# A four-layer graph network on one core: the start of layer 1, the first distance turns of layer 2 and the first sums of layer 3 are ordered anew

## The edit

On TensorE the aggregations of chunks 0 and 1 of layer 1 take turns, piece by piece of `first_split`. On ScalarE the table of the root is loaded ahead of the raw copies, the root comes after five copies and not three, and the credit that lets `agg(0, c)` start is given after the last raw copy and not after ScalarE's 8 rows of x. On VectorE the variance is handed to the root ahead of two clears. In layer 2 the inner products of distance turns 0 and 1 are put among the transposes, and their norms are added after `h_columns(5)`. In layer 3 the first sums follow 4 groups behind and not 6, and 10 and not 4 filler matmuls stand ahead of `y_columns(0)`. 

```diff
@@ tensor: agg
-                    if l == 0 and c == 0:
+                    if l == 0 and c < 2:
                         pe.wait_ge(s["first_split"], ...)
...
-            agg(0, 0)
+            for c0, c1 in first_parts:
+                for c in range(2):
+                    agg(0, c, range(c0, c1))
             for l in range(3):
-                if l == 0:
-                    agg(0, 1)
-                    mix(0, 0)
-                else:
-                    mix(l, 0)
+                mix(l, 0)
@@ tensor: layer 2
-            for g in range(1, 6):
+            def inner_products(n):
+                c, g = factor_turns[n]
+                start, width = (c * CH + HF, HF) if is_half(n) else (c * CH, CH)
+                for J in (2 * g, 2 * g + 1):
+                    nc.tensor.matmul(PS[:, 2 * (n % 2) + J % 2, 0:width], T[:, J * P:(J + 1) * P],
+                                     T[:, start:start + width], start=True, stop=False)
+            def add_norms(n):
+                c, g = factor_turns[n]
+                start, width = (c * CH + HF, HF) if is_half(n) else (c * CH, CH)
+                for J in (2 * g, 2 * g + 1):
+                    last = nc.tensor.matmul(PS[:, 2 * (n % 2) + J % 2, 0:width], augS[0:AUG, J * P:(J + 1) * P],
+                                            augM[0:AUG, start:start + width], start=False, stop=True)
+                last.then_inc(s["dist_ready"], 1)
+            h_columns(1)
+            pe.wait_ge(s["aug_copied"], 1)
+            pe.wait_ge(s["bulk_copied"], 1)
+            inner_products(0)
+            h_columns(2)
+            inner_products(1)
+            for g in range(3, 6):
                 h_columns(g)
-            pe.wait_ge(s["aug_copied"], 1)
             pe.wait_ge(s["aug_loaded"], 32)
+            add_norms(0)
+            add_norms(1)
+            h_columns(6)
+            h_columns(7)
             for n, (c, g) in enumerate(factor_turns):
+                if n < 2:
+                    continue
...
-                if n < 2:
-                    h_columns(6 + n)
@@ tensor: layer 3
-            keep_busy(4)
+            keep_busy(10)
...
-            for i in range(NG + 6):
+            for i in range(NG + 4):
...
-                if 0 <= i - 6:
-                    first_sums(i - 6)
+                if 0 <= i - 4:
+                    first_sums(i - 4)
@@ scalar
-            for c in range(3):
+            nc.scalar.preload_act_table_set("sqrt_and_others")
+            for c in range(5):
                 raw_copy(c)
             sqrt("var")
-            for c in range(3, NCH):
+            for c in range(5, NCH):
                 raw_copy(c)
+            act.wait_ge(s["raw_copied"], NCH)
+            act.sem_inc(s["agg_copied"], CREDIT)
...
             act.wait_ge(s["x_rows_act"], 1)
-            act.sem_inc(s["agg_copied"], CREDIT)
@@ vector
             dve.sem_inc(s["stats_done"], 1)
+            ts(S("var"), S("var"), LN_EPS, ALU.add)
+            dve.sem_inc(s["act_asked"], 1)
             V.memset(ones[:, :], 1.0).then_inc(s["ones_back"], 1)
             link(V.memset(hs0[:, :, 3 * F1:HW], 0.0))
-            ts(S("var"), S("var"), LN_EPS, ALU.add)
-            dve.sem_inc(s["act_asked"], 1)
```

More of the change, by code:

```diff
@@ L860, in _ @@
             last.then_inc(s["augT_ready"], 1)
-            for g in range(1, 6):
+            def inner_products(n):
[18 more added lines that the diff above has]
+            for g in range(3, 6):
                 h_columns(g)
-            pe.wait_ge(s["aug_copied"], 1)
             pe.wait_ge(s["aug_loaded"], 32)
+            add_norms(0)
+            add_norms(1)
+            h_columns(6)
+            h_columns(7)
             for n, (c, g) in enumerate(factor_turns):
+                if n < 2:
+                    continue
                 if n < 7:
                     pe.wait_ge(s["bulk_copied"], (1, 1, 2, 2, 2, 2, NCH)[n])
-                if n >= 2:
-                    pe.wait_ge(s["gap_ready"], n - 1)
+                pe.wait_ge(s["gap_ready"], n - 1)
                 start, width = (c * CH + HF, HF) if is_half(n) else (c * CH, CH)
```

## The computation

```python
# layer 0: attention by cosine
P = softmax(beta * (x @ x.T) / (norm2 @ norm2.T + 1e-07) + (1 - adj) * -1e9); f = P @ x
# layer 1: three graph convolutions, widths 20, 20, 128
h = relu(adj @ (x @ W1) + b1); h = relu(adj @ (h @ W2) + b2); h = relu(adj @ (h @ W3) + b3)
f = relu(h + x)
# layer 2: hyperbolic attention; a factor for every pair of rows from their distance,
#          h = proj(mobius_add(proj(mobius_matvec(W, x)), bias))
support_t = einsum('ij,ijd->id', sigmoid(scores) * adj, logmap(h[:, None], h[None, :]))
# layer 3: mask = (adj < 0.5) & ~eye; adj holds only 0 and 1, so sens is one number
S = where(mask, sens, 0); f = S @ (x @ W + B)
```

## The kernel as it stood

| | |
|---|---|
| median of 3 runs | 1428.53 us (1427.75 to 1428.55) |
| the profiled execution | 1428.62 us, span 1426.8 us |
| busy: PE, DVE, ACT | 91%, 81%, 69% |
| chain that ended last: PE, DVE, ACT | 44%, 26%, 21% |
| granted PE clock 466 to 478, 480 to 488, 490 to 540 us | 1.00, 0.50, 1.00 |
| granted PE clock 630 to 649, 651 to 655, 657 to 663 us | 0.50, 1.00, 0.50 |
| granted PE clock 1286 to 1291, 1292 to 1294, 1295 to 1340 us | 1.00, 0.50, 1.00 |

### Profiler output for the unedited kernel

One profiled execution on the slowest core, in us unless ns is written; L12 is line 12 of the kernel. 1 busy time (PEld: TensorE's weight loads), 2 busy tenths in 40 slices (PEclk: granted clock), 3 DMA queues, 4 the chain that ended last, 5 costly groups with the idle time before them and its releaser, 6 DMA issues.

```text
span 1426.8 us, 24052 instructions
## 1 busy us (share of the span) xinstructions
PE 1292.1 (91%) x9467; PEld 940.8 (66%) x9467; DVE 1158.1 (81%) x1912; ACT 985.3 (69%) x1442; POOL 134.5 (9%) x93
## 2 busy tenths in 40 slices
PE   7999999999999999848788879479999999988997
PEld 5777777777777755443222222179999999637886
DVE  5777877877877723586999999899999999998994
ACT  6888888888888311156899999967888656555003
POOL 1000000000000000002544455300000000000000
PEclk9999999999999899967888898889999999999999
DMA  6455555555554100012343445586776776200002
GB/s 180 148 162 164 162 165 162 156 170 163 156 162 136 37 1 1 1 63 93 133 142 130 134 140 163 182 275 236 237 251 230 244 242 224 93 1 1 1 1 60
DMA packets 150511, 192.65 MB, mean 135 GB/s; under 512 B 9526, under 2 KB 121055, under 8 KB 149983
## 3 DMA queue, kind: packets, MB, share of 16 engines
q1 hardware_dynamic: 150206, 190.58, 41.5%
q0 software_dynamic: 192, 0.54, 0.1%
HBM read 147.02 MB, written 44.07 MB: 134 GB/s over the span
## 4 chain that ended last, share of the span: by engine, by line
PE 44%; DVE 26%; ACT 21%; issue 7%; DMA 1%; SPq 0%; DVEq 0%; ACTq 0%
PE PS L724 15%; PE PS L697 10%; PE PS L972 8%; DVE arena L2051 7%; DVE arena L2043 5%; PE PS L775 5%; ACT arena L1260 4%; ACT arena L1246 4%; ACT PS L1266 4%; ACT arena L1294 3%; ACT PS L1254 2%; PE PS L681 2%; DVE scal L1472 2%; PE PS L793 2%; DVE arena L1653 1%
## 5 line engine op out<-in xcount | busy, mean ns | idle before, releaser
L724 PE MATMUL PS<-A,arena 128*128 128x129 f32 x2048 | 261.9, 281 | 5.0 <-DVE arena L1653 5.0
L922 PE MATMUL PS<-T,arena 128*128 128x129 f32 x2048 | 246.0, 277 | 15.0 <-DVE arena L2051 14.9
L922 PEld LDWEIGHTS PS<-T,arena 128*128 128x128 f32 x2048 | 237.3, 193 | 18.4 <-issue 15.8
L724 PEld LDWEIGHTS PS<-A,arena 128*128 128x128 f32 x2048 | 240.4, 193 | 7.3 <-DVE arena L1653 5.8
L1294 ACT ACTIVATE arena<-arena,scal 128x512 f32<-128x512 f32 x256 | 170.3, 713 | 80.9 <-DVE arena L2043 80.8
L1653 DVE TENSOR_TENSOR arena<-arena,adjT 128x1024 f32<-128x1024 f32 x128 | 156.8, 1225 | 82.7 <-ACT arena L1124 82.3
L875 PE MATMUL PS<-T 128*128 128x512 f32 (+1 forms) x288 | 177.8, 703 | 38.5 <-DVE arena L1983 38.2
L697 PE MATMUL PS<-T 128*128 128x512 f16 x768 | 187.5, 380 | 0.0
L1643 DVE SCALAR_TENSOR_TENSOR arena<-arena,PS 128x1024 f32<-128x1024 f32 x128 | 156.3, 1221 | 21.4 <-PE PS L697 8.1
L1117 ACT ACTIVATE arena<-arena,scal 128x512 f32<-128x512 f32 x256 | 169.2, 710 | 0.0
L1124 ACT ACTIVATE arena<-arena,par 128x1024 f32<-128x1024 f32 x128 | 159.0, 1242 | 0.3 <-DVE arena L1643 0.3
(11 more groups left out here) (205 smaller groups left out, 1643.7 us busy)
## 6 DMA issues: line engine op xcount, KB each, us to landing
arena<-in_adj_dram SPq DMA_DIRECT2D x128, 512.0 KB, 3.6
A<-factor SPq DMA_DIRECT2D x128, 512.0 KB, 4.5
factor<-arena SPq DMA_DIRECT2D x136, 256.0 KB, 2.6
arena<-row_scalar SPq DMA_DIRECT2D x14, 256.0 KB, 4.0
A<-in_x_dram SPq DMA_DIRECT2D x4, 512.0 KB, 6.1
x_spill<-A SPq DMA_DIRECT2D x1, 2048.0 KB, 6.2
h_spill<-arena SPq DMA_DIRECT2D x4, 512.0 KB, 4.2
T<-h_spill SPq DMA_DIRECT2D x4, 512.0 KB, 5.2
```

Of the source, the lines that this page charges most:

```text
L724: last = nc.tensor.matmul(out_group(c, k), ring[n % NR][:, at:at + P], X1[:, J, :], start=(J == 0 and k in (0, KT - 1)), stop=(J == NT - 1 ...
L922: last = nc.tensor.matmul(out2(c)[:, k // 2, k % 2, :], wbuf[n % NW][:, at:at + P], Trow1[:, J, :], start=(J == 0 and k % 2 == 0), stop=(J ...
```

## On the chip

New time over old: 0.9958, so close to no change.

The changed kernel takes 1422.12 us (median of 6 runs, 1421.81 to 1423.76); the kernel before, measured beside it, takes 1428.30 us (1427.75 to 1429.07). The ratio is 0.9958, 95% interval 0.9947 to 0.9969, or 6.0 us less (4.4 to 7.6). A second measurement of both gave 1420.99 us against 1427.75 us, ratio 0.9952 (0.9940 to 0.9964).

The account below looks back on a forecast made before the run. The prediction took three starts as each bound by something else: VectorE before the first mix, TensorE in layer 2, VectorE before layer 3's first sums. Gains of 1.5, 0.7 and 2.3 us gave 1428.5 - 4.5 = 1424.0 us, range 1420.2 to 1427.3.

Parts of the forecast that it names:

- the start of layer 1: Between layers 0 and 1: table loaded earlier, so projections and VectorE behind them come about 1.3 us earlier; taken as 1.5 us.
- layer 2: Inner products among the transposes: norms of turn 0 and bulk group 7 come some 0.7 us earlier, despite the half clock.
- layer 3: Before the first sums: sums of two groups fill TensorE's waits for VectorE, and fillers may keep the clock up; 2.3 us.
- the way to a slower kernel: First mix of layer 1: idle TensorE's clock halves, costing 4.5 us, layer 2 more; 1431.5 us; slower by over 0.2%: 0.08.

## Looking back

### Why the prediction was right, and where it was not

The forecast of 1424.0 us, 4.5 us less, was right in direction and range (1420.2 to 1427.3 us); the kernel takes 1422.1 us. The sum had three terms: 1.5 us for the start of layer 1, 0.7 us for layer 2, 2.3 us for layer 3. Only the last is borne out by the runs. That the total came near is in part luck, as the first term did not arrive.

**Main cause.** The largest share of the gain of 6.0 us that the runs show is layer 3's. There TensorE starts the first sums 4 groups behind and so works on them while it would wait for VectorE: with the sums 6 groups behind and 4 fillers for 10 put back, the kernel took 1424.7 us, and the ratio to the kernel before rose from 0.9952 or 0.9958 to 0.9974, 2.3 to 3.1 us. The intervals overlap, but its nine executions took 1423.3 to 1426.6 us, and ten of the changed kernel's eleven less than any of them. For layer 2 the runs disagree: the inner products among the transposes, alone in the kernel before, gave 2.0 us (0.3 to 3.7), but with them alone put back the changed kernel took 1422.2 us and lost nothing. The rearranged start of layer 1, alone in the kernel before, gave nothing: ratio 1.0005 (0.9994 to 1.0016).

**Start of layer 1, predicted 1.5 us: the step failed.** The prediction read rightly that the root's table load held the raw copies and TensorE. It took VectorE's way to the first mix as what sets that point, with the early aggregations off it. That is so in the profiled pair, and the mix did come 1.8 us earlier after the first columns (25.87 us before, 24.08 after). What failed is that this would stay: the aggregations, done sooner, left TensorE idle for 2.02 us, its clock fell from 2.4 to 1.2 GHz, and the work from the mix on took 107.44 us and not 104.14. I had this as the way to a slower kernel, at 4.5 us, and left it out of the sum; it took 3.3 us. Three traces with the early aggregations and a mix after 24.1 us show a loss of 3.3 us, one a loss of 1.7 us. What shows the idle time to be the cause is the kernel with eight fillers in it: mix after 24.07 us, then 104.14 us, and 1419.0 us in all. Its ratio of 0.9934 (0.9913 to 0.9955) is 2.6 to 3.4 us below the changed kernel's two, though the intervals overlap, and one of its four executions took 1423.4 us.

In other executions of the same code the half clock begins earlier, at 472 to 474 us and not at 478 to 481, the projections and aggregations are late themselves (in the trace of this part alone the mix waited for the aggregations and not for VectorE), and the mix comes after 26.8 to 27.0 us, with 104.1 us behind it. By sums of both stretches, the six traces with this part and no filler there took 129.9 to 131.5 us, and the three without it took 130.0, 131.4 and 132.1 us: on the whole no difference that traces show. Only when they are sorted by where the first fall lies do two outcomes stand apart: with an early fall 130.9 and 131.1 us with the part against 131.4 and 132.1 without, with a late one 131.5 us in three traces of four against 130.0.

By the Trainium skill, page "ScalarE: Activation LUTs", section "What ACT_TABLE_LOAD costs", a table load takes about 1283 ns whatever the set; this trace agrees, 1.28 us. What moved it from the path is only its place, from 473.50 to 466.27 us, while TensorE still had the last sums of layer 0.

**Layer 2, predicted 0.7 us: the mechanism holds, the size is open.** The inner products fill TensorE's waits for bulk groups, and the first gap comes sooner: 12.5 to 13.1 us after `h_columns(0)` in seven traces, 13.6 to 14.7 us in the three without the part. I took the half clock as given for the whole stretch. But with the waits filled it also comes back sooner, 7 to 10 us after `h_columns(0)` in the seven traces and 11 to 13 us in the three. After the gap the clock falls a second time, in all ten. In the kernel before it then stayed at 0.50 until 663 us, through most of turns 2 and 3; in the changed kernel it was back at 658 us. That is the draw of the clock and not the order's work, since two other traces without the part had it back at 657 and 658 us. The stage took 40.6 to 41.6 us with the part, and 41.8, 42.0 and 44.4 us without. So the 3.4 us between the first two traces are mostly such a draw, and the two timed comparisons, 2.0 us (0.3 to 3.7) and nothing, hold the predicted 0.7 us between them.

**Layer 3, predicted 2.3 us: right for the order, not settled for the fillers.** Without a fall of the clock the stage took 126.95 us with the sums 6 behind and 125.00 us with 4. A round bound by VectorE is 1.98 us with 1.00 us of TensorE's work (0.33 and 0.67), and two such rounds are filled: 2 x 0.98 = 1.96 us against 1.95 measured. Where the clock falls, the old order loses 0.8 to 1.4 us more (127.78 and 128.33 us). It fell in 2 of 5 traces with four fillers and in none of 5 with ten, which fits the fillers' purpose and does not show it. TensorE's gain reaches the end of the kernel, though just: ScalarE's last copy had waited 2.20 us for TensorE and now waits for nothing, so a further start of TensorE's sums ahead of VectorE's masks should bring nothing; that wasn't tried.

**What stays open.** Layer 3's part put back and the two others added alone make 3.6 to 5.1 us of the 6.0 us (2.3 to 3.1 for layer 3, 2.0 for layer 2, and -0.7 to 0 for the start of layer 1). Each part put back in turn makes less, 1.6 to 4.1 us (2.3 to 3.1 for layer 3, 0.3 to 1.1 for the start of layer 1, and 1.0 to 0.1 us the wrong way for layer 2). Both fall short of 6.0 us, within the intervals. Whether the parts help one another, as the start of layer 1 might by the 0.3 to 1.1 us, is not settled, and layer 3's part alone in the kernel before was not run.

### What to carry to other kernels

When a change lets TensorE finish its work ahead of another engine, look at the idle time that this opens just before a stretch that is all TensorE's: here 2 us of it cost 3.3 us, more than the 1.8 us won, and in the profiled execution eight throw-away matmuls of 0.24 us each brought them back. Put work that is ready into the waits of a pipelined loop, by a shorter lag, as long as the producer keeps pace; the gain is the number of rounds moved times the gap in each. Where the clock can fall, compare the same stretch in several traces before you believe a difference of 2 us.

### What the runs showed of the hardware

The idle times before the mix sort the traces in a way I had not expected to be so sharp: 0 to 0.99 us in six of them, and the clock stayed at 1.00; 1.95 to 2.63 us in the other four, and it fell in all four. Yet 1.70 us in layer 3 let it fall in 2 of 5 traces, so the length of the idle time alone does not settle it. The first fall, between layers 0 and 1, came mostly with TensorE hardly idle, and at another place in each trace: with the start of layer 1 rearranged alone, at 474 us, when TensorE was busy for all of 472 to 474 us with transposes and products of 20 columns. It lasted until 485 to 492 us. In code that is the same up to the mix, the mix came after 24.05 to 24.08 us in four traces and after 26.78 and 26.98 us in the two with the earliest fall. The Trainium skill, page "TensorE: Matmul & The Clock Gate", section "What's actually happening", calls the number of slow matmuls at a kernel's start "run-variable". This fall lies inside the kernel, and it varied too: seven traces of the same code drew it between 472 and 481 us, and it lasted from 6 to 18 us. Why the clock falls there with TensorE busy, no run took apart.
